# Gathering part of the edges by small column copies in a four-layer graph network

## The edit

The node table is kept a second time in SBUF, transposed: 64 partitions by 12,500 nodes (`columns`). The setup and the node stages write it with TensorE transposes and ScalarE copies. In each block the last 128 edges of one half (in the third stage, of both halves) are no longer gathered: ScalarE and VectorE copy one 4-byte element on 64 partitions for each such edge from `columns` into `picked`, at an address that is loaded from `names` into a register. `PICKS` gives the borders between ScalarE's one to three portions and VectorE's: of 128 copies a block ScalarE makes 96, 80 and 80 in the first, second and fourth stage, of the third stage's 256 it makes 128. So a block has 15, 15, 14 and 15 gathers. TensorE adds `picked` to the turned rows, and takes over sums that VectorE or ScalarE made (the own row in the second stage, the step between maxima in the fourth); the first stage's edge features take 8 instead of 32 matmuls a block. Every engine's sequence is rewritten so that it works at different distances ahead, and the stores are issued by SyncE. The DMA scratch is halved.

```diff
+TAIL = P
+FIRST = 32896
+COPIED = {0: (1, 1), 1: (1, 1), 2: (2, 2), 3: (1, 1)}
+PICKS = {0: ((64, 96, 96), (64, 96, 96)), 1: ((48, 80, 80), (48, 80, 80)), 2: ((64, 128, 128), (64, 128, 128)), 3: ((48, 80, 80), (48, 80, 80))}
...
+        wide = sb("wide", [P, N])
+        columns = wide[0:F, :]
+        column_bytes = columns.bitcast(U8)
...
+        def load_tailed(sp, buf, array, b, s, first):
+
+            for half in range(2):
+                rows = array[bass.ds(b[half], BK)]
+                cols = half * T
+                sp.dma_start(buf[:, cols:cols + 4], rows[0:HALF].rearrange("(p j) -> p j", j=4)).then_inc(s, 16)
+                sp.dma_start(buf[:, cols + 4:cols + 7], rows[HALF:BK - TAIL].rearrange("(p j) -> p j", j=3)).then_inc(s, 16)
+                if half >= first:
...
+                                 ).then_inc(s, 16)
+
+        def load_names(sp, names, b, s, copied):
+
+            for half in range(copied):
+                sp.dma_start(names[:, half * TAIL:(half + 1) * TAIL],
+                             where_d[bass.ds(b[half], BK)][BK - TAIL:BK].rearrange("(o e) -> o e", o=1)).then_inc(s, 16)
+
+        def gather(g, table, idx, s, copied):
             for j in range(T):
                 for half in range(2):
-                    nc.gpsimd.indirect_dma_start(
-                        g[:, j * P + half * F:j * P + (half + 1) * F], None, table,
-                        IND(ap=idx[:, half * T + j:half * T + j + 1], axis=0)).then_inc(s, 16)
-
-        GOT = 2 * T * 16
-
...
+        def pick(engine, copy, picked, names, lo, hi):
+
+            to = picked[:].bitcast(U8)
+            for k in range(lo, hi, 32):
+                _, places = nc.values_load_multi_w_load_instructions(
+                    names[0:1, k:min(k + 32, hi)], engines=(engine,), min_val=FIRST, max_val=FIRST + 4 * (N - 1),
+                    skip_runtime_bounds_check_because="they are four times the number of a node, plus FIRST")
+                for i, place in enumerate(places):
+                    half, e = divmod(k + i, TAIL)
+                    last = copy(to[half * F:(half + 1) * F, 4 * e:4 * e + 4], column_bytes[:, bass.ds(place - FIRST, 4)])
+            return last
...
+        def pick_dve(picked, names, layer, par):
+
+            return pick(mybir.EngineType.DVE, same_values, picked, names, PICKS[layer][par][2], COPIED[layer][par] * TAIL)
...
+        def ahead_by(fn, it, par, k):
+
+            if isinstance(it, int):
+                if 0 <= 2 * it + par + k < NB:
+                    fn((2 * it + par + k) // 2, (par + k) % 2)
+            else:
+                turn = (par + k) // 2
+                fn(it + turn if turn else it, (par + k) % 2)
...
+        def blocks(step, eng):
+
+            for b in range(-2, 2):
+                step(b // 2, b % 2)
+            with eng.Fori(1, NIT - 1) as it:
+                step(it, 0)
+                step(it, 1)
+            for b in range(NB - 2, NB + 1):
+                step(b // 2, b % 2)
...
+        def tail_order(t):
+
+            return t[:, 0:HALF - TAIL].rearrange("f (p j) -> f j p", j=3)
...
+        def turn_tail(out, g, picked, copied, start):
+
+            if copied == 1:
+                nc.tensor.matmul(out, g[:, (T - 1) * P:T * P], ident[:], start=start, stop=False, skip_group_check=True)
+            return nc.tensor.matmul(out, ident[:], picked[:], start=start and copied == 2, stop=True, skip_group_check=True)
+
+        def column_view(c, a):
+
+            t = columns.rearrange("f (p c i a) -> f a c i p", c=NC, i=NPR, a=2)
+            return t[:, a, bass.ds(c, 1), :, :]
+
+        def turned_view(p, a):
+
+            return p[a * F:(a + 1) * F, 0:NPR, 0:NP].unsqueeze(1)
...
+                        def begin_sum(it, par):
                             pe.wait_ge(ea_copied[par], it + 1)
-                            pe.wait_ge(gathered[par], GOT * (it + 1))
                             for q in range(Q):
-                                if q < Q - 1:
-                                    wait_reuse(pe, msg_ready[q][1 - par], it + par)
...
-                                    j = 4 * q + jj
-                                    nc.tensor.matmul(in_order(zT[q])[:, jj, :], g[par][:, j * P:(j + 1) * P], ident[:],
-                                                     start=True, stop=False)
-                                    for half in range(2):
-                                        mm = nc.tensor.matmul(in_order(zT[q])[:, jj, :], wpad[:, half * T + j, :],
-                                                              eaT[par][:, half * P:(half + 1) * P],
-                                                              start=False, stop=(half == 1))
-                                mm.then_inc(z_ready[q][par], 1)
+                                    nc.tensor.matmul(in_order(zT[q])[:, jj, :], wpad[:, jj, :], eaT[par][:, q * P:(q + 1) * P],
+                                                     start=(jj == 0), stop=False, skip_group_check=True)
+
+                        def end_sum(it, par):
+                            pe.wait_ge(gathered[par], GOT[par] * (it + 1))
+                            for j in range(4):
+                                mm = nc.tensor.matmul(in_order(zT[0])[:, j, :], g[par][:, j * P:(j + 1) * P], ident[:],
+                                                      start=False, stop=True, skip_group_check=True)
+                            mm.then_inc(z_ready[0][par], 1)
+                            for jj in range(3):
+                                nc.tensor.matmul(tail_order(zT[1])[:, jj, :], g[par][:, (4 + jj) * P:(5 + jj) * P], ident[:],
+                                                 start=False, stop=True, skip_group_check=True)
+                            pe.wait_ge(picked_act[par], parts_of(0, par) * (it + 1))
+                            pe.wait_ge(picked_dve[par], it + 1)
+                            turn_tail(zT[1][:, HALF - TAIL:HALF], g[par], picked[par], COP[par], False
+                                      ).then_inc(z_ready[1][par], 1)
 
...
+                        def step(it, par):
+                            ahead_by(end_sum, it, par, 0)
+                            ahead_by(turn_features, it, par, 1)
+                            ahead_by(begin_sum, it, par, 1)
+                            ahead_by(turn_out, it, par, 0)
+                            ahead_by(count, it, par, 1)
+                        blocks(step, pe)
...
+                        def step(it, par):
+                            ahead_by(relu, it, par, 0)
+                            ahead_by(features, it, par, 1)
+                            ahead_by(pick_first, it, par, 2)
+                            ahead_by(give, it, par, 0)
+                            ahead_by(pick_second, it, par, 2)
+                        blocks(step, act)
...
+                        def step(it, par):
+                            ahead_by(scan, it, par, 0)
+                            ahead_by(histogram, it, par, 1)
+                            ahead_by(copies, it, par, 2)
+                        blocks(step, dve)
...
+                        def begin_sum(it, par):
                             for q in range(Q):
-                                wait_reuse(pe, z_made[q][1 - par], it + par)
-                                for jj in range(4):
-                                    j = 4 * q + jj
-                                    mm = nc.tensor.transpose(in_order(gT[q])[:, jj, :], g[par][:, j * P:(j + 1) * P], ident[:])
-                                mm.then_inc(g_turned[q][par], 1)
...
+                        def step(it, par):
+                            ahead_by(end_sum, it, par, 0)
+                            ahead_by(turn_own, it, par, 1)
+                            ahead_by(multiply, it, par, 0)
+                            ahead_by(begin_sum, it, par, 1)
+                            ahead_by(turn_out, it, par, 0)
+                        blocks(step, pe)
...
+                        def step(it, par):
+                            ahead_by(relu, it, par, 0)
+                            ahead_by(pick_first, it, par, 2)
+                            ahead_by(give, it, par, 0)
+                            ahead_by(pick_second, it, par, 2)
+                            ahead_by(pick_third, it, par, 1)
+                        blocks(step, act)
...
+                        def step(it, par):
+                            ahead_by(fill, it, par, 1)
+                            ahead_by(scan, it, par, 0)
+                            ahead_by(copies, it, par, 2)
+                        blocks(step, dve)
...
                         def load(it, par):
                             rows = block_rows(sp, 2 * it + par)
-                            wait_reuse(sp, gathered[par], it * GOT)
+                            wait_reuse(sp, picked_act[par], parts_of(2, par) * it)
+                            wait_reuse(sp, picked_dve[par], it)
```

(173 more changed lines are left out.)

455 lines of the change are left out of this document (343 added, 112 removed).

## What the kernel has to compute

```python
for each layer L:                      # x: (12500, 64), src, dst: (400000,), dst sorted
    h = maximum(layernorm(x), 0)
    x = x + layer_L(h)
# edge part of each layer
L0: segment_sum(relu(h[src] + edge_attr_10 @ W_edge + b_edge), dst)
L1: segment_max(relu(concat(h[dst], h[src] - h[dst]) @ W1 + b1) @ W2 + b2, dst)
L2: segment_sum((h @ W.T + b)[src] * out_degree**-0.5, dst) * in_degree**-0.5
L3: softmax over the edges of a destination of m = relu(h[src] + edge_attr_64) + EPS;
    segment_sum(m * softmax, dst)
```

## Baseline

| what | value |
|---|---|
| time, median of 3 runs (lowest to highest) | 16755.17 us (16754.98 to 16757.22) |
| the profiled execution: its time, its span | 16755.38 us, 16753.7 us |
| busy: POOL, DVE, PE, PEld, ACT | 12358.2, 6802.5, 6564.9, 5710.0, 2370.5 us |
| POOL, busy share of the span | 74% |
| DMA, mean rate | 99 GB/s |

### Its profile

How to read it: one execution, slowest core, us unless ns; L and a number is a source line. 1 busy time by engine, 2 the same in 40 slices (tenths; PEclk the granted TensorE clock), 3 DMA queues, 4 the chain that set the end, 5 groups by cost and what they waited for, 6 DMA issues and landing times. The chain is left out here.

```text
span 16753.7 us, 144683 instructions
## 1 busy us (share of the span) xinstructions
PE 6564.9 (39%) x36852; PEld 5710.0 (34%) x36852; DVE 6802.5 (41%) x7639; ACT 2370.5 (14%) x4095; POOL 12358.2 (74%) x13058
## 2 busy tenths in 40 slices
PE   4666666665333333333311111111113333343434
PEld 4566556664222222222211111111113333333333
DVE  5555555554333333333321111111125666666665
ACT  1111111111111111111100000000002222222222
POOL 6777777776677777777777777777777777777775
PEclk7766677666666666666655555555556666666666
DMA  3333333332344444444322222222225555555552
GB/s 98 97 97 97 97 97 97 97 97 64 83 106 106 106 106 106 106 106 106 87 58 66 66 66 66 66 66 66 66 56 135 145 145 145 145 145 145 145 145 84
DMA packets 2538218, 1664.67 MB, mean 99 GB/s; under 512 B 1744493, under 2 KB 2045976, under 8 KB 2538054
## 3 DMA queue, kind: packets, MB, share of 16 engines
q1 hardware_dynamic: 1666054, 616.14, 15.0%
q0 software_dynamic: 417408, 431.46, 14.6%
q10 hardware_dynamic: 454720, 616.68, 10.3%
HBM read 919.51 MB, written 743.50 MB: 99 GB/s over the span
## 5 line engine op out<-in xcount | busy, mean ns | idle before, releaser
L307 POOL DMA_INDIRECT e_g<-table,e_idx x9408 | 8876.2, 943 | 2937.1 <-issue 2840.7
L307 POOL DMA_INDIRECT e_g<-table,e_sd x3136 | 2962.5, 945 | 1037.7 <-issue 939.3
L825 PE MATMUL e_zT<-ident,e_g 128*128 128x128 f32 x3136 | 900.2, 384 | 2541.3 <-DMA e_g<-table,e_idx 2541.3
L328 DVE TENSOR_TENSOR_SCAN e_R<-e_same,e_R,e_gT 128x512 f32<-128x512 bf16 x392 | 501.8, 1280 | 3420.7 <-PE e_gT L738 3400.2
L535 DVE TENSOR_TENSOR e_hot_low<-e_numbers,e_low 128x1024 bf16<-128x1024 f32 x784 | 956.6, 1220 | 1749.3 <-PE e_cnt L441 1731.5
L738 PE MATMUL e_gT<-ident,e_g 128*128 128x128 f32 x1568 | 385.9, 428 | 3220.8 <-DMA e_g<-table,e_idx 3220.8
L825 PEld LDWEIGHTS e_zT<-ident,e_g 128*128 128x128 f32 x3136 | 735.4, 289 | 2578.5 <-DMA e_g<-table,e_idx 2347.5
L684 DVE TENSOR_TENSOR_SCAN e_R<-e_reset,e_R,e_zW 128x512 f32<-128x512 bf16 x392 | 501.7, 1280 | 2650.3 <-PE e_zW L641 2623.1
L738 PEld LDWEIGHTS e_gT<-ident,e_g 128*128 128x128 f32 x1568 | 307.5, 224 | 3292.1 <-DMA e_g<-table,e_idx 3292.1
L460 PE MATMUL e_zT<-e_eaT,e_wpad 80*128 80x128 f32 x6272 | 1411.1, 369 | 0.0
L959 ACT COPY e_o<-e_oT 128x512 f32<-128x512 f32 x784 | 458.6, 586 | 6684.2 <-PE e_oT L950 6681.7
(11 more groups left out here) (233 smaller groups left out, 10482.2 us busy)
## 6 DMA issues: line engine op xcount, KB each, us to landing
stream<-e_o ACTq DMA_DIRECT2D x1176, 256.0 KB, 3.7
e_same<-same_d SPq DMA_DIRECT2D x1568, 128.0 KB, 3.2
stream<-e_o ACTq DMA_DIRECT2D x392, 512.0 KB
e_g<-table,e_idx POOLq DMA_INDIRECT x9408, 2.5
own_at_start<-e_zero SPq DMA_DIRECT2D x196, 512.0 KB
e_own<-own_at_start SPq DMA_DIRECT2D x784, 128.0 KB
e_eh<-in_edge_attr SPq DMA_DIRECT2D x784, 128.0 KB
maxes<-e_max ACTq DMA_DIRECT2D x196, 512.0 KB
```

Source lines behind the costliest of these rows:

```text
L307: nc.gpsimd.indirect_dma_start(g[:, j * P + half * F:j * P + (half + 1) * F], None, table, IND(ap=idx[:, half * T + j:half * T + j + 1], a ...
L825: nc.tensor.matmul(in_order(zT[q])[:, jj, :], g[par][:, j * P:(j + 1) * P], ident[:], start=True, stop=False)
```

## Forecast, written ahead of the run

The prediction took GpSimd's issue of gathers, 1.248 us each, to bound every edge stage. 16,755 - 1,223 for removed gathers + 70 for tables and first copies = 15,602; it predicted 15,600 us, range 15,520 to 16,000.

## Timing with the edit

Run time went down by 6.2%.

The changed kernel takes 15717.75 us (median of four runs, 15712.97 to 15719.12) against 16755.39 us for the kernel before: a ratio of 0.938, with a 95% interval of 0.9364 to 0.9396, so 1,038 us or 6.2% faster. The profiled execution's span is 15715.7 us.

A forecast was written before the change was run, and what follows sets the result against it.

The forecast's parts named there:

- GpSimd's issue of gathers: All edge stages: GpSimd's gathers, 1.248 us each, set the time; removing 5 of 64 a block saves 1,223 us.
- forecast to fit: All four stages: added copies fit beside ScalarE's and VectorE's work within 18.7 us a block, 17.5 in the third.
- The step that failed: the price of a copy: Column copies on ScalarE and VectorE: 60 to 70 ns plus some 40 for the register load, about 110 ns.
- The term for the third stage's second gather: Third stage: the second gather removed from each block was counted as saved in full, at 1.248 us a gather.
- The extra term: Setup and node stages: writing transposed tables and the first blocks' copies add an estimated 70 us, partly hidden.
- The rival: Edge stages: a copy with its register load takes 200 ns, so time is near 18,800 us; slower 0.10.

## Looking back

### Why the prediction was right, and which term was mis-sized

**What bounds it.** The prediction had GpSimd's issue of gathers as the pace of every edge stage, 1.248 us each. That was right, and it is the main cause of the measured gain: 980 of 12,544 gathers are gone, at 1.248 us 1,223 us, of which 1,059 came through. With all gathers put back and everything else of the change kept, the kernel took 16798.4 us beside 16787.5 for the kernel before: the gain is gone to within 0.1%. So moving sums to TensorE, reordering each engine's sequence and moving the stores to SyncE bring no gain by themselves; that they serve the copies by freeing VectorE and ScalarE is argued here, not tried.

**Stages one, two and four.** The copies were forecast to fit beside the work that ScalarE and VectorE have. They do: these stages lost 242.5, 244.0 and 244.4 us, one gather a block, and GpSimd keeps its 1.248 us.

**The step that failed: the price of a copy.** The prediction estimated 60 to 70 ns for the copy and 40 for its share of the register load, which no row of the kernel before shows, together about 110 ns, and concluded that 128 copies on each engine fit "closely" into the third stage, where 14 gathers leave 116 ns a copy on VectorE and 127 on ScalarE. Measured there, a copy took 123 ns on VectorE, 1599.2 / 20,877 = 77 busy and 46 of idle time while its address is loaded, and 135 on ScalarE, 2051.0 / 20,885 = 98 and 37. So the share of the load was nearly right, and the copy was sized too low, above all on ScalarE, where copies start (3.14 - 0.19) / 31 = 95 ns apart. VectorE's block is thus 128 x 0.123 + 2 x 1.28 = 18.3 us and ScalarE's 128 x 0.135 + 2 x 0.58 = 18.4, against 17.47 for 14 gathers; the block that the trace shows lasts 18.3. Over 196 blocks the excess, (18.29 - 17.47) x 196 = 161 us, is what the stage lacks. In the two runs in which VectorE had time to spare, with a quarter of the copies left out and with 256 and 128 copies in turn, a copy cost the same 125 ns there, so this is its price and not a wait. The term for the third stage's second gather was sized at 245 us and came to 85.

The runs bear out that this is the cause. With a quarter of these copies left out and the same 14 gathers, the stage went from 3584.8 to 3445.9 us. With 128 copies and 15 gathers it took 3669.4 us without a pause, with 256 and 128 in turn 3546.6 us without a pause. Which of the two engines would hold the stage alone was not tried; in the trace neither has idle time to speak of beside its loads, 22.4 us on VectorE and 13.3 on ScalarE of 3000.

**How long a copy lasts and how far apart copies start.** The trace has ScalarE's copies at 189 ns each, 95 ns apart. The Trainium skill, page "ScalarE: Activation LUTs", section "What ACT_TABLE_LOAD costs", gives an ACTIVATE with immediate scale and bias 186 ns and 0.833 ns an element, and says that back-to-back ones overlap by about 93 ns; estimated from these figures, one of 4 elements takes 189 ns and the next starts 96 ns after it, and this trace's copies agree. VectorE's copies last 191 ns on average and start (2.39 - 0.19) / 31 = 71 ns apart in the quickest runs of 32. The Trainium skill, page "VectorE: DVE Perf Modes", section "The DRAIN you can't avoid", says that the next operation does not start until the pipe is empty, and adds that one that isn't held starts earlier; this trace shows the second case.

**The extra term.** The transposed tables and the first blocks' copies were put at 70 us, an estimate that no row carried; the time outside the four stages grew by 21. This covered part of the miss: 1,059 - 21 = 1,038 us measured against 1,223 - 70 = 1,153 forecast.

**The rival.** A copy of 200 ns would have made it slower, 18,800 us. The copies last 190 ns, which is close to that, but they overlap; the number that counts is the one from start to start, with the load: 123 and 135 ns.

### What to carry to other kernels

Where one engine's fixed cost per instruction sets the pace, work moved off it pays in full only until the engines that take it over reach the same pace: compute their block time with the start-to-start cost of the small instruction and with what feeds its address, not with its duration. Near that limit try a finer split: with 256 and 128 copies in turn, which is half a gather more a block, the third stage was 38 us shorter than with 256 in every block. And when a change has many parts, put the one part back that the theory names: here that alone took away the gain.

### What the runs showed of the hardware

- Loading 32 addresses into registers took 1.96 us on ScalarE and 2.10 us on VectorE (medians in the third stage), 61 and 66 ns each, beside 3.14 us and about 2.4 us for the 32 copies that use them. Part of a load runs beside the copies in front of it; 37 and 46 ns a copy stayed as idle time. That time counts as "issue" and not as busy, so an engine that reads 67% busy (2018 of 3000 us on VectorE) was full.
- The median time of a gather on GpSimd was 944 ns in four profiled executions and 947 in two. Over 12,544 gathers 3 ns are 38 us. The kernel before took 16,755 us in the first runs and mostly about 16,787 in the later ones; that this is the same difference is likely, but no profile of the later runs shows it.
- Column copies on two engines, (20,877 + 20,885) / 3000 = 14 in every us of the third stage, did not slow a gather: its median stayed at 944 ns.
